# Splitting two dense weights and four experts' low halves in quarters on GpSimd

## The diff under test

`split` of w1 and of w2 (128x2048 each) becomes four pairs of 128x512, high quarter and low quarter in turn, each pair with its own wait and its own count on `s_w12_split`; those that wait for it wait for 8 in place of 2. The four low halves of experts on GpSimd (128x1216) become four instructions of 128x304 each, the count going up with the last.

```diff
+        def quarters(ap):
+            cols = ap.shape[1] // 4
+            return [ap[:, q * cols:(q + 1) * cols] for q in range(4)]
...
-            sp.wait_ge(s_w12_split, 2)
+            sp.wait_ge(s_w12_split, 8)
...
             pool.wait_ge(s_w1_loaded, 16)
-            split(pool, w1_hl, raw_w1, s_w12_split, own + 1)
+            for hi, lo, whole in zip(quarters(flat(w1_hl[:, 0])), quarters(flat(w1_hl[:, 1])), quarters(flat(raw_w1))):
+                own += 1
+                halve(pool, hi, lo, whole, s_w12_split, own)
             pool.wait_ge(s_w2_loaded, 16)
-            split(pool, w2_hl, raw_w2, s_w12_split, own + 2)
-            own += 2
+            for hi, lo, whole in zip(quarters(flat(w2_hl[:, 0])), quarters(flat(w2_hl[:, 1])), quarters(flat(raw_w2))):
+                own += 1
+                halve(pool, hi, lo, whole, s_w12_split, own)
...
             def low_expert(e):
                 pool.wait_ge(s_we_high, HIGH_ORDER.index(e) + 1)
-                hi, lo, whole = expert(e, 0), expert(e, 1), we_raw[e][:, :]
-                pool.tensor_tensor(lo, whole, hi.bitcast(f32), ALU.subtract).then_inc(s_we_split_p, 1)
+                for hi, lo, whole in zip(quarters(expert(e, 0)), quarters(expert(e, 1)), quarters(we_raw[e][:, :])):
+                    last = pool.tensor_tensor(lo, whole, hi.bitcast(f32), ALU.subtract)
+                last.then_inc(s_we_split_p, 1)
...
-            dve.wait_ge(s_w12_split, 2)
+            dve.wait_ge(s_w12_split, 8)
...
-            pe.wait_ge(s_w12_split, 2)
+            pe.wait_ge(s_w12_split, 8)
```

## What the kernel has to compute

```python
def _L0_cond_ref(x, timestep_embed, ...):          # adaptive-norm transformer block
    x1 = _ln(x) * (1.0 + scale1) + shift1
    qkv = (x1 @ qkv_w + qkv_b).reshape(Bc, Tc, 3, H, DH)
    attn = jax.nn.softmax(q k^T * DH ** -0.5)       # 16 heads of 128, 16 sequences of 128 tokens
    x = x + gate1 * ((attn @ v) @ out_w + out_b)
    x2 = _ln(x) * (1.0 + scale2) + shift2
    h = jax.nn.gelu(x2 @ ffn_w1 + ffn_b1, approximate=False)
    return x + gate2 * (h @ ffn_w2 + ffn_b2)        # w1 256 x 1024, w2 1024 x 256

def _L0_ffn_ref(h, ...):                           # 16 experts, top 4, and a shared expert
    g = jnp.einsum('nh,ehi->eni', h, w_gate)
    u = jnp.einsum('nh,ehi->eni', h, w_up)
    y = jnp.einsum('eni,eih->enh', jax.nn.silu(g) * u, w_down)
    return jnp.einsum('enh,ne->nh', y, comb) + sg * shared

x = x + _L0_ffn_ref(_L0_cond_ref(x, cond_2048, ...), ...)   # x: 16 x 128 x 256, f32
```

## Where the time went without the edit

| | |
|---|---|
| median of 3 runs | 927.97 us (925.65 to 932.4) |
| span of the profiled execution | 921.2 us |
| PE busy | 901.7 us (98%) |
| DVE busy | 580.0 us (63%) |
| ACT busy | 497.3 us (54%) |
| POOL busy | 271.5 us (29%) |
| PE's share of the chain that ended last | 90% |
| `L1058` DVE, 128x512, x64 | mean 983 ns |

### Profiler output for the unedited kernel

One profiled execution on the slowest core, in us unless ns is written; L12 is line 12 of the kernel. 1 busy time (PEld: TensorE's weight loads), 2 busy tenths in 40 slices (PEclk: granted clock), 3 DMA queues, 4 the chain that ended last, 5 costly groups with the idle time before them and its releaser, 6 DMA issues.

```text
span 921.2 us, 17668 instructions
## 1 busy us (share of the span) xinstructions
PE 901.7 (98%) x5590; PEld 795.2 (86%) x5590; DVE 580.0 (63%) x1381; ACT 497.3 (54%) x1379; POOL 271.5 (29%) x218
## 2 busy tenths in 40 slices
PE   8999999999999999998999999999998999999997
PEld 6898989898989898987988878888887888888887
DVE  6754545545454545366555666885778766666788
ACT  3644454545454554553454546755566666666732
POOL 3030302104003021027000044477755444444400
PEclk9999999999999999999999999999999999999999
DMA  6999999401010010012000120143937334436392
GB/s 204 340 300 288 284 277 290 108 4 49 1 52 1 3 52 1 1 52 92 24 1 23 60 95 23 43 174 127 360 98 253 118 111 122 122 109 225 122 303 92
DMA packets 81284, 115.24 MB, mean 125 GB/s; under 512 B 6953, under 2 KB 69806, under 8 KB 80944
## 3 DMA queue, kind: packets, MB, share of 16 engines
q1 hardware_dynamic: 38144, 55.80, 18.8%
q10 hardware_dynamic: 36192, 41.12, 16.8%
q0 software_dynamic: 6864, 17.19, 5.2%
HBM read 54.35 MB, written 59.60 MB: 124 GB/s over the span
## 4 chain that ended last, share of the span: by engine, by line
PE 90%; DVE 6%; ACT 2%; issue 1%; POOL 0%; DVEq 0%; ACTq 0%; POOLq 0%
PE bank L1552 50%; PE bank L1960 8%; PE bank L1659 6%; PE bank L1638 6%; PE bank L1980 4%; PE bank L1647 3%; PE bank L1912 3%; PE bank L1984 2%; PE bank L1939 2%; PE bank L1969 1%; PE bank L1970 1%; PE bank L1560 1%; PE bank L1819 1%; PE bank L1569 1%; DVE acc L1526 1%
## 5 line engine op out<-in xcount | busy, mean ns | idle before, releaser
L989 DVE TENSOR_TENSOR hid_area<-bank,hid_area 112x128 fp32r<-112x128 f32 (+3 forms) x321 | 136.5, 425 | 142.4 <-ACT hid_area L736 107.3
L1552 PE MATMUL bank<-tok_area,arena_a 128*128 128x512 f32 x762 | 205.6, 406 | 0.2
L1552 PEld LDWEIGHTS bank<-tok_area,arena_a 128*128 128x128 f32 x762 | 137.2, 190 | 25.5 <-issue 1.0
L719 ACT ACTIVATE work<-bank,negm 128x128 f32<-128x128 f32 x256 | 90.5, 368 | 95.8 <-DVE negm L1051 95.7
L712 ACT ACTIVATE work<-bank,bqk_sb 128x512 f32<-128x512 f32 x128 | 88.3, 690 | 71.1 <-PE bank L1552 68.5
L1552 PE MATMUL bank<-arena_a,tok_area 128*128 128x256 f32 x768 | 108.2, 291 | 0.0
L653 POOL DMA_INDIRECT ys<-y_ring,dest x79 | 79.2, 1003 | 98.3 <-ACT y_ring L896 89.7
L435 POOL TENSOR_TENSOR arena_a<-raw,fixed 128x1536 fp32r<-128x1536 f32 x7 | 19.2, 2747 | 284.8 <-DMA bv_sb<-in_bv 284.8
L1960 PE MATMUL bank<-wE,hid_area 128*128 x474 | 95.7, 337 | 2.7 <-issue 2.4
L1552 PEld LDWEIGHTS bank<-arena_a,tok_area 128*128 128x128 f32 x768 | 96.6, 192 | 0.0
L1552 PE MATMUL bank<-hid_area,x_area 128*128 128x512 f32 x384 | 96.0, 399 | 0.0
(11 more groups left out here) (191 smaller groups left out, 1588.1 us busy)
## 6 DMA issues: line engine op xcount, KB each, us to landing
hs<-h_even ACTq DMA_DIRECT2D x1, 36448.0 KB, 151.8
work<-hs SPq DMA_DIRECT2D x79, 134.0 KB, 2.2
we_raw<-in_we SPq DMA_DIRECT2D x16, 608.0 KB, 8.1
y_all<-ys SPq DMA_DIRECT2D x8, 1024.0 KB, 11.5
raw<-in_wqkv SPq DMA_DIRECT2D x8, 768.0 KB, 5.4
work<-in_x SPq DMA_DIRECT2D x4, 512.0 KB, 5.8
acc<-h_even SPq DMA_DIRECT2D x1, 2048.0 KB, 18.8
raw<-in_w SPq DMA_DIRECT2D x2, 1024.0 KB, 5.8
```

The costliest lines, as they stand in the source:

```text
L719: last = nc.scalar.activation(probs[:, m, i], SC_BANK[m][:, i * T:i * T + T], ACT.Exp, bias=negm[:, m, i:i + 1], scale=SCALE, accum_out=rs ...
L989: return nc.vector.tensor_tensor(target, whole, high.bitcast(f32), ALU.subtract)
L1552: last = nc.tensor.matmul(out_ap, stationary(s), moving(m), start=start and i == 0, stop=stop and i == len(PARTS) - 1)
```

## A guess before measuring

The prediction took TensorE, busy 98% of the span, to bound the kernel. Winning 2.2 us of its wait and about 1.3 us of clock, 3.5 us in sum, gave 924.5 us, range 920.5 to 928.5.

## On the chip

The edit hardly moved the run time (-0.45%).

The changed kernel takes 923.9 us (median of 15 runs, 921.67 to 927.36) against 927.97 us (15 runs, 923.78 to 932.4); the ratio of the two is 0.9955, with a 95% interval of 0.9939 to 0.997. That is 4.1 us less (by the interval 2.8 to 5.7), where 3.5 were forecast.

The account below looks back on a forecast made before the run.

Parts of the forecast that it names:

- What bounds the kernel: Whole kernel: TensorE bounds it, busy 98% of the span, so only its idle time and its clock can be won.
- GpSimd holds VectorE for a whole instruction: At w2's split: VectorE's softmax division took 3.97 us during GpSimd's 3.59 us instruction, 0.69 us with GpSimd idle.
- The size of the gain: At the softmax division: 2.2 us of TensorE's wait and about 1.3 us of clock won, in sum 3.5 us.
- what was to be left: After the change: about 1 us of TensorE's 3.16 us wait stays; of the clock's 1.7 us about 1.3 is won.
- One long GpSimd instruction cost 4.9 us: At w2's split: one long GpSimd instruction cost TensorE 3.16 us of wait and about 1.7 us of low clock.
- What it adds: GpSimd's splits: both weights end some 3 to 4 us later, each expert's low half about 1 us later, costing nothing.
- The other side: Smaller pieces hit more VectorE instructions, each delayed about 1.3 us, without slack, and TensorE's clock falls twice: about 931 us.

## Looking back

### Why the prediction was right

**The main cause.** The kernel got 4.1 us faster, 927.97 to 923.9 us (ratio 0.9955, 0.9939 to 0.997), because VectorE's softmax division no longer stands behind whole 128x2048 instructions of GpSimd while TensorE waits for it. Before, the division took 3.97 us in place of 0.69, TensorE stood 3.16 us and then ran 4.5 us at a granted clock of 0.62; after, the division takes 1.41 us, TensorE has no idle time there and its clock is 1.00. Where a cut left this wait in (only w2's low half in quarters, or only the experts' low halves), the ratio to the kernel before was 1.0; with no instruction cut but w2's split started after the divisions it was 0.9939.

**What bounds the kernel** was read rightly: TensorE is busy 98% of the span, and only its idle time and clock could be won. In the profiles the gain lies in one stretch of 37 us, where both were visible.

**GpSimd holds VectorE for a whole instruction.** Right, and shown from both sides: by shorter pieces, and by moving whole ones. The Trainium skill, in "SBUF — State Buffer", section "Who interferes with whom", has the port pair that the two engines share as an exclusive lock, kept for the whole instruction by whoever starts first. The trace agrees: GpSimd's instruction ended at 433.65 us and the division, 0.69 us long when free, 0.56 us later, at 434.21. (The free one to compare with came 18 us later, not ten, as the prediction says.)

**The size of the gain.** The prediction had 3.5 us: 2.2 of the wait and 1.3 of the clock, with 1 us of the wait left. Between two equal landmarks on both sides of the splits the changed profile is 4.98 us shorter, so the whole of the wait (3.16 us) and the 1.7 us behind it went. The mis-sized terms are what was to be left: of the wait 1 us was forecast and 0 measured, of the clock's cost 0.4 and 0. The reason is what the prediction passed over in half a sentence: there were two holds in a row, 2.2 us on the small negation ahead of the exponentials by w1's low half and 3.3 us on the division by w2's high half. Of these 5.5 us TensorE's slack, the time it had other work for, covered 2.3 (5.5 - 3.2). The same slack comes out with other holds: w2 in quarters alone left 3.0 us of hold and 0.71 of wait, w2's high half in quarters alone 2.9 and 0.61, both weights in halves 2.4 and 0.03. In quarters the holds are 1.0 us (1.18 less 0.17) on the negation and 0.7 us (1.41 less 0.69) on the division, below that slack. To credit the wait to its last releaser alone gave the right sign and too small a sum. The measured 4.1 us can't tell the two sums apart: its interval, 2.8 to 5.7 us, holds 3.5 and 4.98, and the range of 920.5 to 928.5 us would have held no gain at all as well. What bears the mechanism is the traces and the kernels with one part changed, not the time.

**"One long GpSimd instruction cost 4.9 us"** was wrong as put: it took both. With w1 alone in quarters and w2's 3.6 us instruction whole, TensorE waited 0.66 us (ratio 0.9956); with w2 alone in quarters 0.71 us (0.9935).

**What it adds.** Right: the two weights' splitting takes 2.8 us longer (19.6 us against 16.8), forecast 3 to 4, and no engine waited for it. (By the prediction's own rows it would have been 4.9: 1.1 for each low half and 1.4 for each high one. Those rows' quarters took 1.24 and 1.45 us, w1's and w2's 1.04 and 1.37.) The experts' low halves take 0.4 us more each (9.59 us for three against 8.35), not 1 us, and with them alone in quarters the ratio was 1.0 (0.9978 to 1.0022).

**The other side**, more VectorE instructions each held by 1.3 us, with the clock falling twice, did not come: four were held in place of three (two negations and both divisions, before one negation and both divisions), but each for 0.7 to 1.0 us, within the slack (a negation after them by 0.2 us more).

**What stays open.** Of the 4.98 us won in the stretch 4.1 are in the medians, a difference within the interval. In the two profiles the stretch from 695 to 709 us is 0.8 us longer after the change, where the experts' quarters run. The traces put this down to the clock and not to the quarters: behind TensorE's wait for expert 9's halves, 1.74 us long, the granted clock fell to 0.50 from 700 to 702 us, and it did so too, for 0.9 us more, with w1 and w2 alone in quarters and the experts whole (wait 1.90 us), but not in a second profile of the changed kernel (wait 1.73 us, clock 1.00, 0.3 us longer). In the times the kernel without the experts' quarters, 0.9934 (0.9909 to 0.9958), can't be told from the changed one.

### What to carry to other kernels

When a short VectorE instruction between two on-chip operands shows several times its usual length, look for the GpSimd instruction that ends just before it does; if TensorE waits behind it, cut that instruction to below the slack, or start it after the step that it hits, which gave the same here within the intervals (0.9939 against 0.9955). Follow the chain back past the last releaser, since holds add up before slack runs out, and removing any one of them can be nearly enough (0.66 or 0.71 us of 3.16 was left). Don't cut what nobody waits behind: the experts' quarters gave nothing.

### What the runs showed of the hardware that I had not expected

- Which VectorE instruction is held depends on its operands and kind, not on its size. SBUF is the core's working memory, PSUM the banks that TensorE writes. In the kernel before, a 128x512 TENSOR_TENSOR with one input in PSUM took 0.69 us while GpSimd ran; the same operation and shape with both inputs in SBUF is the division, held to 3.97. A 128x4 negation (TENSOR_SCALAR, in SBUF) took 2.38 us, 0.17 when free, while a 128x512 reduction out of PSUM took 0.69 us during the same GpSimd instruction:

```profile
421.81 3.60 POOL L435 TENSOR_TENSOR arena_b<-raw,fixed 128x2048 fp32r<-128x2048 f32 x1 [4.83 <-DMA raw<-in_w]
423.85 0.69 DVE L1072 TENSOR_TENSOR work<-bank,bv_sb 128x512 f32<-128x512 f32 x1
...
425.49 4.61 POOL L437 TENSOR_TENSOR arena_b<-raw,arena_b 128x2048 fp32r<-128x2048 f32 x1
...
427.02 0.69 DVE L1048 TENSOR_REDUCE rmax<-bank 128x4 f32<-128x512 f32 x1 [1.38 <-PE bank L1638]
427.75 2.38 DVE L1051 TENSOR_SCALAR negm<-rmax 128x4 f32<-128x4 f32 x1
```

  A 128x4 reciprocal in SBUF was let through: with w2's split started one division later it took 0.17 us at 437.50, in the midst of a GpSimd instruction that ran from 436.53 for 3.60 us, and the division right behind it was held to 2.97.
  The same page of the Trainium skill, section "SBUF: two separate sides", gives the lock to VectorE instructions in a two-port performance mode or with two SBUF inputs; the division and the two instructions that read PSUM agree with that. The negation has one input, so by that sentence it would have run in such a mode, which no run here shows.
- VectorE does get its turn between two GpSimd instructions only 0.08 us apart, and GpSimd then pays: in the changed kernel its low piece took 1.62 us where the division came in between, 1.28 us elsewhere.
- The clock's fall is not given by the length of the wait ahead of it. Around the splits it looked so: waits of 0.6 to 0.7 us left the clock at 1.00, and the one of 3.2 us put the next 4.5 us at 0.62 in all three kernels that had it, 1.7 us on top of the wait. But near 182 us TensorE stood 3.46 us in one profile and ran on at 1.00, and 1.90 us in another and then ran at 0.50 from 184 to 186 us. So the 1.7 us were a cost of this place, and the same wait elsewhere may cost only itself.
